# Attention scores from float32 products or from pairs of float16 parts

### What does this kernel compute?

```python
kv_c = kv @ W_kvc                       # 128 latent values of each key
q_c = q @ W_dq
q_nope = (q_c @ W_uq).reshape(b, lq, H, HD).transpose(0, 2, 1, 3)   # 16 heads of 128
q_rope = _rope(q_c @ W_qr ...)                                      # 16 heads of 64
k_nope = (kv_c @ W_uk).reshape(b, lk, H, HD)
k_rope = _rope(kv_c @ W_kr, lk)
scores = (einsum('bhqd,bkhd->bhqk', q_nope, k_nope) + einsum('bhqr,bkr->bhqk', q_rope, k_rope)) * scale
good = (k_ids <= qs) & (k_ids >= qs - LOOKBACK)
attn = softmax(where(good, scores, NEG))
out = x + einsum('bhqk,bkhd->bqhd', attn, v) @ W_o                  # then the feed-forward part
```

### Which lines change?

Queries and keys of the narrow scores are held as float16 parts, scaled by powers of two: an upper part, a lower part made by subtraction, and for the keys a third one (the upper part over -4096). A score is the sum of three float16 products. GpSimd makes the upper and third parts of the next tile's keys in the second stage, VectorE subtracts in the third and copies all into place in the fourth. GpSimd rounds the rotary queries, ScalarE the latent ones, and VectorE subtracts both. The rotary queries are projected ahead of the latent ones. The values are turned from the float16 keys, so ScalarE copies both halves at once. The setup gets a list of small factors (`score_factors`, seventeen operations on single columns) and one more sum of squares.

```diff
 # project: the rotary products now stand ahead of the latent ones
+                    wait(pe, S["rope_ab"], G)
+                    for j in range(GH // 2):
...
 # scores
-                        nc.tensor.matmul(bk[:, j * KW:(j + 1) * KW], ql[g % 2][:, hh, :], kwin[:, :], start=False, stop=False)
-                        if j % pair == pair - 1:
-                            mm = nc.tensor.matmul(bk[:, (j + 1 - pair) * KW:(j + 1) * KW], qrt[g % 2][:, hh // 2, :],
-                                                  krz[:, hh % 2 + 1 - pair:hh % 2 + 1, :], start=False, stop=(j == HU - 1))
+                        for q, k in ((0, 0), (0, 1), (1, 2)):
+                            nc.tensor.matmul(o, q16[g % 2][:, q, hh, :], kk[:, k, :], start=False, stop=False)
+                        if j % 2:
+                            for q, k in ((0, 0), (0, 1), (1, 2)):
+                                mm = nc.tensor.matmul(bk[:, (j - 1) * KW:(j + 1) * KW], qr16[g % 2][:, q, hh // 2, :],
+                                                      kr3[:, k, :, :], start=False, stop=(j == HU - 1 and q == 1))
...
 # GpSimd, rope_add
+                        nc.gpsimd.tensor_tensor(tA[:, :, :], tA[:, :, :], tB[:, :, :], ALU.add).then_inc(S["rope_sum"], 1)
+                        pool.wait_ge(S["rope_sum"], G + 1)
+                        wait(pool, S["sc_done"], G - 1)
+                        nc.gpsimd.tensor_tensor(qr16[g % 2][:, 0, :, :], tA[:, :, :], pk12.unsqueeze(2).to_broadcast([P, GH // 2, P]),
+                                                ALU.mult).then_inc(S["rope_hi"], 1)
...
 # VectorE
+                def take_keys(i):
...
+                    nc.vector.tensor_copy(keys, staged).then_inc(S["keys_in"], 1)
+                    dve.wait_ge(S["mask_parts"], 2 * i + 2)
+                    nc.vector.tensor_tensor(mask[:, :], mask4[:, KW:2 * KW], maskt[:, :], ALU.add).then_inc(S["win_ready"], 1)
+                def latent_low(i, g):
...
+                    nc.vector.scalar_tensor_tensor(out=q16[g % 2][:, 1, :, :], in0=q16[g % 2][:, 0, :, :], scalar=lsc,
+                                                   in1=ps_qa[:, :].rearrange("p (h n) -> p h n", h=GH),
+                                                   op0=ALU.mult, op1=ALU.subtract).then_inc(S["ql_ready"], 1)
+                def rope_low(i, g):
...
+                    nc.vector.scalar_tensor_tensor(out=qr16[g % 2][:, 1, :, :], in0=qr16[g % 2][:, 0, :, :], scalar=LOW, in1=tA[:, :, :],
+                                                   op0=ALU.mult, op1=ALU.subtract).then_inc(S["qr_ready"], 1)
 # VectorE, tile: the new calls, in this order
-                        if ends:
+                        if ends and W > 1:
                             windows(i + 1, off)
-                        if u == 1 and not last:
+                        if u == 1 and not last and W > 1:
                             norm(i + 1, S["rstd_ready"], S["xn_ready"])
...
+                        if W == 1 and ends:
+                            take_keys(i + 1)
+                        if W == 1 and u == 1 and not last:
+                            norm(i + 1, S["rstd_ready"], S["xn_ready"])
+                        if W == 1 and u == 2 and not last:
+                            stage_low(i + 1)
                         dve.wait_ge(S["exp_done"], U + 1)
...
+                        if W == 1 and g < NG - 1:
+                            latent_low(i, g + 1)
+                            rope_low(i, g + 1)
...
                         p_low(U, u % 2)
```

More of the change, by code:

```diff
@@ L41 @@
 NARROW = 96
+LOW = 4096.0
 NEG = -1e30
@@ L216, in key_windows @@
             krz = win[:, at:at + 2 * KW].rearrange("p (n k) -> p n k", n=2)
-            kvwin = win[0:KB, 3 * at:4 * at].bitcast(F16).rearrange("p (s w n) -> p s w n", s=2, w=W)
+            kvwin = win[0:KB, 7 * LK // 4:2 * LK] if W == 1 else win[:, 3 * at:4 * at]
+            kvwin = kvwin.bitcast(F16).rearrange("p (s w n) -> p s w n", s=2, w=W)
             wide = win[:, 2 * LK:4 * LK].rearrange("p (r j n) -> p r j n", r=2, j=GH)
@@ L222, in key_windows @@
             return KB, KW, kwin, krz, kvwin, ol
+        halves = win[:, 0:2 * LK].bitcast(F16)
+        keys, staged = halves[:, 0:9 * NARROW], halves[:, 9 * NARROW:18 * NARROW]
+        kk, st_kk = (k[:, 0:3 * NARROW].rearrange("p (s k) -> p s k", s=3) for k in (keys, staged))
+        kr3, st_kr = (k[:, 3 * NARROW:].rearrange("p (s n k) -> p s n k", s=3, n=2) for k in (keys, staged))
+        factors = sb("factors", [P, 18])
+        um, iu, w1, w2, qsc, lsc, nkn, sexp, nsexp, i34, u1i, nk12, pk12 = (factors[:, n:n + 1] for n in range(13))
+        rk, rk4 = factors[:, 14:16], factors[:, 16:18]
         mask4 = sb("mask", [P, LK], BF16)
@@ L235, in build @@
         qrt = [sb(f"qrt{n}", [P, GH // 2, P]) for n in range(2)]
+        q16 = [q[:, :, :].rearrange("p h n -> p (h n)").bitcast(F16).rearrange("p (s h n) -> p s h n", s=2, h=GH) for q in ql]
+        qr16 = [q[:, :, :].rearrange("p h n -> p (h n)").bitcast(F16).rearrange("p (s h n) -> p s h n", s=2, h=GH // 2) for q in qrt]
         tA = sb("tA", [P, GH // 2, P])
@@ L462, in turn_keys @@
                     pe.wait_ge(S["qc_ready"], i + 1)
-                    for w in range(W):
-                        mm = nc.tensor.transpose(ps_prep[0:KB, w * P:(w + 1) * P], kwin[:, w * KB:(w + 1) * KB], identf[:, :])
+                    if W == 1:
+                        for n in range(2):
+                            mm = nc.tensor.transpose(ps_prep[0:KB, 0:P].bitcast(F16)[:, n * P:(n + 1) * P], kk[:, n, :], identh[:, :])
+                    else:
+                        for w in range(W):
+                            mm = nc.tensor.transpose(ps_prep[:, w * P:(w + 1) * P], kwin[:, w * P:(w + 1) * P], identf[:, :])
                     mm.then_inc(S["kt_done"], 1)
@@ L470, in project @@
                     pe.wait_ge(S["qc_ready"], i + 1)
+                    wait(pe, S["rope_ab"], G)
+                    for j in range(GH // 2):
+                        c = g * GH // 2 + j
+                        o = ps_qb[:, j * P:(j + 1) * P]
+                        for w, q in ((0, 0), (0, 1), (1, 0)):
+                            nc.tensor.matmul(o, qr1[:, w, c, :], qcs[:, 0, q, :], start=(w + q == 0), stop=False)
+                        nc.tensor.matmul(o, qr2h[:, c, :], qcs[:, 1, 1, :], start=False, stop=False)
+                        mm = nc.tensor.matmul(o, qr2l[:, c % 4, :], qcs[:, 1 + c // 4, 0, :], start=False, stop=True)
+                    mm.then_inc(S["qr_done"], 1)
                     wait(pe, S["ql_ready"], G)
@@ L479, in project @@
                     mm.then_inc(S["ql_done"], 1)
[L480 to L488, removed]
                 def scores(i, u):
@@ L498, in scores @@
                         pe.wait_ge(S["win_ready"], i + 1)
+                        if W == 1:
+                            pe.wait_ge(S["keys_in"], i + 1)
                     bk = ps_s[u % 2]
@@ L672, in q_out, with square @@
                 nc.scalar.activation(csT[:, :, :], ps_prep[:, 2 * P:4 * P].rearrange("p (k n) -> p k n", k=2),
-                                     ACT.Identity, scale=undo[:, 2:3]).then_inc(S["qc_hi"], 1)
+                                     ACT.Identity, scale=w2).then_inc(S["qc_hi"], 1)
             count = [0]
-            def square(src, side, n, columns=None):
+            def square(src, side, n, columns=None, to=0):
                 for c in columns or range(0, src.shape[1], 1024):
@@ L682, in square @@
                     nc.scalar.activation(psplit[:, :, :].rearrange("p s n -> p (s n)")[:, 0:w], src[:, c:c + w], ACT.Square,
-                                         accum_out=ssq[:, side, n, c // 1024:c // 1024 + 1]).then_inc(S["squared"], 1)
+                                         accum_out=ssq[:, side, n, to + c // 1024:to + c // 1024 + 1]).then_inc(S["squared"], 1)
                     count[0] += 1
@@ L695, in _ @@
             square(stf, 0, 1)
+            square(kr_sb[:, 0:2, :].rearrange("p k n -> p (k n)"), 1, 4, to=1)
             square(ternf[:, 8192:10240], 1, 1)
@@ L727, in _ @@
             square(ternf[:, 0:8192], 1, 0, (3072,))
+            act.wait_ge(S["score_scale"], 1)
             q_out(0)
@@ L753, in keys_out @@
                     wait(act, S["pv_done"], i * NU)
-                    nc.scalar.activation(kvwin[:, 0, :, :], ps_prep[0:KB, 0:W * P].rearrange("p (w n) -> p w n", w=W),
-                                         ACT.Identity, scale=up[0:KB, 4:5]).then_inc(S["kv_hi"], 1)
+                    if W == 1:
+                        nc.scalar.copy(kvwin[:, :, 0, :], ps_prep[0:KB, 0:P].bitcast(F16).rearrange("p (s n) -> p s n", s=2)).then_inc(S["kv_ready"], 1)
+                    else:
+                        nc.scalar.activation(kvwin[:, 0, :, :], ps_prep[:, 0:W * P].rearrange("p (w n) -> p w n", w=W),
+                                             ACT.Identity, scale=up[:, 4:5]).then_inc(S["kv_hi"], 1)
```

(85 more changed lines are left out.)

20 lines of the change are left out of this document (14 added, 6 removed).

### What does the profiler show before the change?

The page is one execution under the profiler, slowest core; times in us unless marked ns, Lnnn a source line. Parts: engine busy times, 40 slices in busy tenths (PEclk is TensorE's granted clock), DMA queues, the critical chain, the costliest instruction groups (busy, mean ns, idle before and its releaser), DMA issues.

```text
span 791.5 us, 16756 instructions
## 1 busy us (share of the span) xinstructions
PE 725.3 (92%) x5633; PEld 469.3 (59%) x5658; DVE 503.3 (64%) x1293; ACT 470.8 (59%) x1145; POOL 220.0 (28%) x377
## 2 busy tenths in 40 slices
PE   3865979999999999899999999999879999999994
PEld 1343467677777777687677777776534444444442
DVE  6666755566566556665566556557467777777752
ACT  0655555665665565466776676686645656666562
POOL 2053023232232233123232232132212334333231
PEclk9985899999999999999999999999999999999998
DMA  9976014424424324423424324424200000000000
GB/s 305 357 229 188 2 34 113 113 56 120 112 46 126 109 44 126 119 35 114 116 51 123 110 47 126 113 39 120 54 0 15 27 13 27 13 27 27 13 27 27
DMA packets 89428, 68.54 MB, mean 87 GB/s; under 512 B 71729, under 2 KB 74929, under 8 KB 89265
## 3 DMA queue, kind: packets, MB, share of 16 engines
q1 hardware_dynamic: 86064, 57.63, 26.7%
q0 software_dynamic: 3328, 10.49, 4.4%
HBM read 47.08 MB, written 4.19 MB: 65 GB/s over the span
## 4 chain that ended last, share of the span: by engine, by line
PE 77%; DVE 6%; issue 5%; ACT 4%; DMA 3%; POOL 2%; SPq 2%; DVEq 1%; another core or an unknown queue 0%; ACTq 0%; POOLq 0%
PE bank L529 18%; PE bank L606 14%; PE bank L624 7%; PE bank L476 5%; PE bank L518 5%; PE bank L505 5%; PE bank L507 4%; PE bank L411 3%; PE bank L485 2%; PE bank L450 2%; PE bank L477 2%; PE bank L478 2%; PE bank L615 2%; DMA vo<-in_ctxT 1%; PE bank L601 1%
## 5 line engine op out<-in xcount | busy, mean ns | idle before, releaser
L529 PE MATMUL bank<-vo,win 128*128 128x512 f16 x768 | 176.2, 379 | 3.9 <-DVE win L1296 3.9
L974 POOL TENSOR_TENSOR qrt<-tA,tB 128x256 f32<-128x256 f32 x64 | 46.4, 725 | 357.3 <-DVE tB L1289 357.3
L799 ACT ACTIVATE pr_all<-bank,nm 128x96 f32<-128x96 f32 x256 | 83.8, 339 | 103.2 <-DVE nm L1323 103.2
L529 PEld LDWEIGHTS bank<-vo,win 128*128 128x128 f16 x768 | 73.0, 98 | 80.8 <-DVE win L1296 5.2
L1308 DVE TENSOR_TENSOR psplit<-pr_all,psplit 128x384 f16<-128x384 f32 x64 | 35.7, 558 | 130.2 <-ACT psplit L774 130.2
L606 PE MATMUL bank<-tern,xnT 128*128 128x512 bf16 x495 | 113.6, 380 | 1.7 <-issue 1.1
L606 PEld LDWEIGHTS bank<-tern,xnT 128*128 128x128 bf16 x512 | 47.5, 98 | 60.1 <-issue 7.3
L476 PE MATMUL bank<-qcs,projw 128*128 128x128 f16 x768 | 75.3, 220 | 4.1 <-DVE qcs L1206 4.1
L505 PEld LDWEIGHTS bank<-win,ql 128*128 128x128 f32 x512 | 74.8, 193 | 5.6
L505 PE MATMUL bank<-win,ql 128*128 128x96 f32 x512 | 75.1, 270 | 0.0
L1447 DVE SCALAR_TENSOR_TENSOR vo<-bank,small,vo 128x512 f32<-128x512 f32 x64 | 47.9, 750 | 39.4 <-PE bank L606 34.4
(11 more groups left out here) (213 smaller groups left out, 1440.7 us busy)
## 6 DMA issues: line engine op xcount, KB each, us to landing
stage<-in_gate SPq DMA_DIRECT2D x16, 512.0 KB, 4.0
stage<-in_val SPq DMA_DIRECT2D x16, 512.0 KB, 4.8
stage<-in_outw SPq DMA_DIRECT2D x16, 512.0 KB, 5.8
vo<-in_ctxT SPq DMA_DIRECT2D x4, 1024.0 KB, 10.5
tern<-in_wo SPq DMA_DIRECT2D x1, 4096.0 KB, 24.7
stage<-in_uqT SPq DMA_DIRECT2D x1, 1536.0 KB, 14.5
x_all<-in_itok SPq DMA_DIRECT2D x1, 1024.0 KB, 5.2
pt_sb<-psplit SPq DMA_TRANSPOSE x64, 3.1
```

The costliest lines, as they stand in the source:

```text
L529: mm = nc.tensor.matmul(ps_out[:, :], ol[u % 2][:, q, j, :], vo[:, h, w, :], start=(h + w + q == 0), stop=(h == H - 1 and w == 1))
L799: ins = nc.scalar.activation(pr[u % 2][:, j * KW:(j + 1) * KW], ps_s[u % 2][:, j * KW:(j + 1) * KW], ACT.Exp, scale=SCALE, bias=nm[u % 2][ ...
```

### What were the times without the change?

| | before |
|---|---|
| median of three runs | 791.52 us (789.7 to 793.0) |
| profiled execution, its own time | 793.33 us |
| its span | 791.5 us |
| mean granted TensorE clock | 0.971 |
| busy in the span: TensorE, VectorE, ScalarE, GpSimd | 92%, 64%, 59%, 28% |
| busy from 250 to 350 us: TensorE, VectorE, ScalarE, GpSimd | 96.7, 60.8, 57.8, 29.7 us of 100 |
| chain that ended last: TensorE, VectorE, ScalarE | 77%, 6%, 4% |

### What was predicted before the run?

TensorE was taken to bound the attention loop; 11 to 14 us saved over 16 tiles, less about 3 us lost in the setup, gave a forecast of 781 us, range 769 to 795.

### Faster or slower?

Faster: a run takes 1.1% less time than it did.

The changed kernel takes 783.93 us (782.95 to 785.12, four runs) against 792.0 us (789.7 to 793.0): a ratio of 0.989, 95% interval 0.986 to 0.993. The prediction was 781 us. The profiled execution took 785.12 us.

What follows compares the result with a forecast made beforehand.

Steps and rivals of the forecast that it cites:

- The sum, 781 us forecast, 783.9 measured.: Whole kernel: 11 to 14 us saved in the loop, about 3 us lost in the setup, 781 us.
- TensorE sets the pace, and shorter scores save 0.37 us per stage.: Attention loop: scores fall from 1.55 to 1.18 us in each of 64 stages, 24 us if TensorE stays the limit.
- The second stage of a tile has no slack, read from the end of VectorE's list.: Second stage of a tile: VectorE's last subtraction runs until 319.71 us and the next maximum starts there.
- GpSimd's rounding costs about 0.3 us more there, part of it hidden by the earlier rotary products.: Second stage: one more GpSimd operation of about 0.7 us before scaling, partly hidden, about 0.3 us more.
- Both subtractions fit into VectorE's waits.: Each stage: VectorE's two new subtractions, nearest row 0.69 us and rotary one put at 0.45 us, fit its waits.
- The third stage saves little, because TensorE waits there for the low part of the next queries behind the mixing.: Third stage: the low part is made after the mixing, whose time after the scores doesn't change; saves little.
- The setup loses about 3 us.: Setup: the small factor computations cost about 3 us of the loop's saving.
- 0.7 to 0.9 us saved per tile, 11 to 14 us.: Attention loop: 0.7 to 0.9 us of the 1.5 us per tile saved, 11 to 14 us over 16 tiles.
- The strongest way to the other side, 800 us, with TensorE waiting in all stages on the longer chain.: All 64 stages: VectorE, ScalarE, GpSimd chain 0.3 us longer, about +10 us net, 800 us; chance of slower 0.19.

Runs made afterwards that it cites:

- the products alone with early normalizing: Changed kernel without GpSimd's rounding and VectorE's subtractions, exponentials' scale constant, next tile's normalizing ahead of the rotary products again in the second stage: 767.9 us.
- The run with the products alone: Changed kernel with GpSimd's rounding and VectorE's two subtractions left out and the exponentials' scale a constant: 766.44 us, ratio 0.970.
- the first four experiments: Single edits of the changed kernel: rounding left out 775.84 us, constant scale 781.43 us, VectorE's subtractions left out 778.87 us, rotary subtraction reading PSUM 779.21 us.

### Why was the prediction right, and where its steps failed?

The main cause, as the runs show it: shorter score products gain, the work that makes their operands takes half of the saving back, and about a quarter never was to be had. The float16 scores take 1.00 us per stage instead of 1.55, 35 us over 64 stages; the changed kernel is only 8 us faster (783.9 against 792.0). With GpSimd's rounding, VectorE's two subtractions and the exponentials' scale from memory left out the kernel took 766.4 us: 25 us of the 35 arrive. The second stage of each tile accounts for most of the missing 10: there 0.05 of the 0.55 us arrived, over 16 tiles 8 us less. With this work in place it takes 783.9 us: some 17 us of the 25 are gone. Leaving the parts out one at a time gave 8.1 us for the rounding, 5.1 for the subtractions and 2.5 for the scale. And with this work in place but the scores stretched to their old 1.54 us it took 806.0 us, 14.5 us slower than before.

*The sum, 781 us forecast, 783.9 measured.* That the size came out close is in part luck: the saving was 11 us larger than estimated, and its price was larger too. The forecast's net gain was 11 to 14 us from the loop less 3 in the setup; the measured 8 us are 10.1 from the loop less 2.1 behind it.

*TensorE sets the pace, and shorter scores save 0.37 us per stage.* Right in kind, mis-sized. The forecast took 56 ns for a product of 96 columns, the pace of products of 128, in case the weight load set it. It measured 42 ns, three quarters of 56, as the columns are. The saving is 0.55 us per stage, 35 us instead of 24. The pace went with the columns: 83 ns for products of 192. And TensorE did not set the pace in all stages even before, as the next step says.

*The second stage of a tile has no slack, read from the end of VectorE's list.* Right that there is none, and it is the largest single piece: the stage got 0.36 us longer (7.21 to 7.57) where the scores would have given 0.55. With the rounding, the subtractions and the scale from memory left out and the normalizing in its old place it still took 7.06 us. In the kernel before, 4.86 us passed from the maximum to the low probabilities, of which VectorE idled 2.04 waiting for ScalarE and GpSimd, and 2.34 us from there to the next maximum. So it is a chain through three engines that fills the stage, not VectorE's list alone.

*GpSimd's rounding costs about 0.3 us more there, part of it hidden by the earlier rotary products.* Close for that stage: without the rounding the second stage was 0.24 us shorter. In the timelines the scaling starts 1.44 us after the start of GpSimd's sum instead of 0.68, and the sum starts 2.16 us after the maximum instead of 2.70, with the rotary products projected first and the normalizing behind the rotation; 0.22 us are left. The remaining 0.15 us of the 0.36 lie between the low probabilities and the next maximum, where that operation took 0.72 instead of 0.56 us; why wasn't isolated. The forecast had it in that stage alone, but the first and the fourth shortened by 0.05 and 0.26 us as well when it was left out; the whole kernel took 775.8 us.

*Both subtractions fit into VectorE's waits.* This step failed. With both left out the kernel took 778.9 us, 5.1 less. The rotary one was put at 0.45 us; it took 416 ns at best, 729 in the mean of the loop and 1032 at worst, because it is held until GpSimd's operation ends. With one of its operands in PSUM it took 414 ns and the kernel 779.2 us, so being held is nearly the whole price of the two. The latent one, which reads PSUM, took 733 ns with hardly any spread, against the 0.69 taken. The normalizing, which the forecast left out, was moved beside GpSimd's sum and went from 542 to 1061 ns; moved back to where GpSimd is idle it took 0.54 us. The Trainium skill (GPSIMD Engine Reference, Key points) says that GpSimd shares its SBUF interfaces with VectorE and meets it in instructions with two SBUF inputs or in a two-port mode. The durations here agree: the subtraction has two SBUF inputs and is held, and with PSUM as one of them it isn't.

*The third stage saves little, because TensorE waits there for the low part of the next queries behind the mixing.* The size was right (7.81 to 7.62 us), the reason failed in part. TensorE's waits for that low part did grow, from 3.9 to 13.7 us between 150 and 540 us. Before, the mixing did stand on the way: ScalarE's copy of the mixed values waited 0.28 us for it. After, nothing there waits for the mixing; ScalarE is busy from the first exponential to the upper probabilities, and the low part of the next queries stands behind those. Each exponential took 428 instead of 339 ns because its scale is read from memory, 0.36 us per stage. With the scale as a constant the third stage fell to 7.37 us, no other moved, and TensorE's waits for the low part fell to 9.9 us. With the rounding and the subtractions left out as well the stage took 7.31 us, 0.50 less than before. The full diff shows this operand; the forecast put it at nothing without a reason. The Trainium skill (ScalarE: Activation LUTs, "What ACT_TABLE_LOAD costs") puts about 93 ns on each such operand; the 90 ns here agree.

*The setup loses about 3 us.* This failed: the first maximum starts at 100.35 us, at 100.49 before. Over the changed kernel and the seven experiments, all with the factors, it starts between 98.75 and 102.68 us, in the mean at 100.56, so a loss of 3 us doesn't show. That the factor computations stand off the path that sets the start of the loop was not shown.

*0.7 to 0.9 us saved per tile, 11 to 14 us.* Just below: the loop gave 10.1 us, 0.63 per tile. Two of them were lost behind it, which the sum did not have: 228.0 us from the last maximum to the end before, 230.1 after.

*The strongest way to the other side, 800 us, with TensorE waiting in all stages on the longer chain.* It didn't happen (its own +10 us would make 801.5). The chain grew, but in the first and the fourth stage TensorE's own work still counted: these got 0.43 and 0.54 us longer when the scores were stretched by 0.54.

### What carries over to other kernels?

Before a saving on the busiest engine is multiplied by the number of stages, look in each kind of stage for the chain that runs beside that engine; here one stage of four had hardly any room, so nearly a quarter of the saving was gone before any price was paid. Price a new operation by what runs beside it, not by its width alone, and look at its operands: one column of memory in place of a constant cost 90 ns in each of 256 exponentials. Two runs with opposite edits, gain without price and price without gain, settle a small net result faster than taking the price apart.

### What did the runs show of the hardware?

An operation of VectorE on SBUF alone can be held until an operation of GpSimd is over: 0.42 us became 1.03 us beside a scaling of 0.83 us.

The 2.1 us behind the loop go with TensorE's granted clock. The second group of mixing products behind the last maximum, in TensorE's timeline of before:

```profile
568.91 2.76 PE L529 MATMUL bank<-vo,win 128*128 128x512 f16 x12 [2.08 <-DVE win L1296]
```

and of after, with the stretch from 561 to 563 us (busy time of PE, PEld, DVE, ACT and POOL, then the granted clock as a share of 2.4 GHz, the DMA share and GB/s):

```profile
559.09 4.19 PE L552 MATMUL bank<-vo,win 128*128 128x512 f16 x12 [2.50 <-DVE win L1410]
...
561.00:563.00 2.00, 2.00 (x6) 0.55 (x4) 0.00 (x0) 0.00 (x0) 0.00 (x0) 0.50 0.64 122
```

The same twelve products took 2.76 us before, at the full 2.4 GHz, and 4.19 after, partly at 1.2 GHz. TensorE had waited 2.08 and 2.50 us ahead of them. The two experiments whose clock stayed at 1.00 here, the constant scale and the products alone with early normalizing, had waits of 2.13 and 2.14 us and took 228.1 and 228.0 us from the last maximum to the end; the changed kernel and the five other experiments, all with a lower clock here, took 229.7 to 230.1. The run with the products alone was one of these, and its wait was 2.13 us. Each is one profile. What lets the clock fall in one run and not in another wasn't isolated.

Executions of one kernel differ with the clock too: seven of the kernel before, run beside the first four experiments, took from 786.8 us at a mean granted clock of 0.983 to 797.8 us at 0.964.
